# Attention outputs turned by VectorE's 32 by 32 block transposes instead of TensorE transposes

### What does this kernel compute?

```python
# block 0 (causal, gated by a condition)
qkv = (x @ Wqkv).reshape(b, t, 3, H, hd).transpose(2, 0, 3, 1, 4)
scores = jnp.einsum('bhqd,bhkd->bhqk', q, k) * scale
scores = jnp.where(causal, scores, -jnp.inf)
attn = jax.nn.softmax(scores, axis=-1)
out = jnp.einsum('bhqk,bhkd->bhqd', attn, v)
out = out.transpose(0, 2, 1, 3).reshape(b, t, c)
x = x + gt_a[:, None, :] * (out @ Wproj + bproj)
h = gelu(xm @ W1 + b1)
x = x + gt_m[:, None, :] * (h @ W2 + b2)
# block 1 (no causal mask, a padding mask, no gates)
scores = jnp.where(key_padding_mask[:, None, None, :], -jnp.inf, jnp.einsum('blhd,bmhd->bhlm', q, k) / scale)
attn_out = jnp.einsum('bhlm,bmhd->blhd', softmax(scores), v).reshape(B, L, D)
x = x + attn_out @ wo.T + bo
x = x + gelu(normed @ w1.T + b1) @ w2.T + b2
```

### Which lines change?

PE's transposes of o_sb and attn are gone, and so are ACT's copies of o_bank. The products of two head groups now lie side by side in o_bank; DVE turns the whole bank with one block transpose (each 32 by 32 block by itself) into `turned`, takes the reciprocals and multiplies into `packed`, and turns that back into `attnT_full`. The heads come out in another order of rows, so the rows of the projection weights and the bias of v are permuted on the host. ACT makes the high part from SBUF, POOL the low part (before on DVE); ACT copies the projection's result out of PSUM and POOL adds the bias (before both in one DVE pass). The projection stands at slots 12 and 14 (before 14 and 15), DVE's normalisation of the rows at 9 (before 7), and POOL's split of the second layer's attention weights one feed-forward step earlier.

```diff
-SLOT = {"q": (0, 1), "negmaxT": 1, "k": (3, 5), "v": (6, 7), "oT": (8, 9), "attnT": 11, "xT": 12, "proj": (14, 15)}
+SLOT = {"q": (0, 1), "negmaxT": 1, "k": (3, 5), "v": (6, 7), "xT": 12, "proj": (12, 14)}
+TURN, SCALED, TURN_BACK, ATTN_HIGH, PROJ_OUT = (14, 6), (0, 7), (2, 8), 9, 15
...
+        turned = o_flat[:, 0:H * T // 4].rearrange("p (f k n) -> p f k n", f=NF, n=32)
+        attnT_full = o_flat[:, H * T // 4:][:, 0:NF * T].rearrange("p (f n) -> p f n", f=NF)
...
# PE, attend
-                wait(pe, o_copied, g.count(NG, r))
+                wait(pe, o_turned, g.count(NF, r // 2))
+                at = r % 2 * T
...
-                        last = mm(o_bank[32 * j:32 * j + 32, lo:T], v_sb[:, g.mod(VBUFS), kt, h, :],
+                        last = mm(o_bank[32 * j:32 * j + 32, at + lo:at + T], v_sb[:, g.mod(VBUFS), kt, h, :],
...
# PE, step
-                        for r in range(NG):
-                            last = transpose(bank[:, r * P:(r + 1) * P], o_sb[:, gd.mod(2), r, i * P:(i + 1) * P],
-                                             ident[:])
-                        last.then_inc(oT_ready, 1)
...
-                        for f in range(NF):
-                            for i in range(NT):
-                                last = transpose(bank[:, f * T + i * P:f * T + (i + 1) * P],
-                                                 attn[:, i, f * P:(f + 1) * P], ident[:])
-                        last.then_inc(attnT_ready, 1)
...
# ACT
-                    activation(o_sb[:, g.mod(2), r, :], o_bank[:, 0:T], ACT.Copy).then_inc(o_copied, 1)
...
-                        activation(attnT[:, 0], g_bank[0][:].rearrange("p (f n) -> p f n", f=NF), ACT.Copy)\
-                            .then_inc(attnT_hi, 1)
+                        activation(attnT[:, 0], attnT_full, ACT.Copy).then_inc(attnT_hi, 1)
+                    if s == PROJ_OUT and d.within(B):
+                        act.wait_ge(proj_ready, gd.count(1, 1))
+                        wait(act, x_added, gd.count(1))
+                        activation(y_sb[:], g_bank[0][:].rearrange("p (i n) -> p i n", i=NT), ACT.Copy)\
+                            .then_inc(y_copied, 1)
...
# DVE
-                        v.reciprocal(rsum[:, i], o[:, :, HD]).then_inc(rsum_ready, 1)
-                        dve.wait_ge(rsum_ready, gd.count(2, i + 1))
-                        v.tensor_tensor(attn[:, i].rearrange("p (h n) -> p h n", n=HD), o[:, :, 0:HD],
-                                        rsum[:, i].unsqueeze(2).to_broadcast((P, H, HD)), ALU.mult)\
-                            .then_inc(attn_ready, 1)
...
-                        v.tensor_tensor(attnT[:, 1], g_bank[0][:].rearrange("p (f n) -> p f n", f=NF), attnT[:, 0],
-                                        ALU.subtract).then_inc(attnT_lo, 1)
...
-                        v.tensor_tensor(y_sb[:], g_bank[0][:].rearrange("p (i n) -> p i n", i=NT),
-                                        bias_rows[:, layer].unsqueeze(1).to_broadcast((P, NT, D)), ALU.add)\
-                            .then_inc(y_copied, 1)
...
+            def turn(g, f):
+                dve.wait_ge(pv_done, g.count(NG, 2 * f + 2))
+                wait(dve, attn_ready, g.count(NF, f - 1))
+                v.transpose(turned[:, f].rearrange("p k n -> p (k n)"), o_bank[:]).then_inc(o_turned, 1)
+
+            def scale(g, f):
+                dve.wait_ge(o_turned, g.count(NF, f + 1))
+                v.reciprocal(rsum[:, f], turned[:, f, :, HD]).then_inc(rsum_ready, 1)
+                dve.wait_ge(rsum_ready, g.count(NF, f + 1))
+                wait(dve, attnT_ready, g.count(NF, f - 1))
...
+                v.tensor_tensor(packed[:, f].rearrange("p (q e d) -> p e q d", e=2, d=HD),
+                                turned[:, f, :, 0:HD].rearrange("p (e q) d -> p e q d", e=2),
+                                rsum[:, f].rearrange("p (e q) -> p e q", e=2).unsqueeze(3)
+                                .to_broadcast((P, 2, T // 32, HD)), ALU.mult).then_inc(attn_ready, 1)
+
+            def turn_back(g, f):
+                dve.wait_ge(attn_ready, g.count(NF, f + 1))
+                wait(dve, attnT_lo, g.count(1))
+                v.transpose(attnT_full[:, f], packed[:, f]).then_inc(attnT_ready, 1)
...
# POOL
+            def attention_low(g):
+                pool.wait_ge(attnT_hi, g.count(1, 1))
+                g_.tensor_tensor(attnT[:, 1], attnT_full, attnT[:, 0], ALU.subtract).then_inc(attnT_lo, 1)
+
+            def biased(layer, g):
+                pool.wait_ge(y_copied, g.count(1, 1))
...
+                g_.tensor_tensor(y_sb[:], y_sb[:], bias_rows[:, layer].unsqueeze(1).to_broadcast((P, NT, D)),
+                                 ALU.add).then_inc(y_biased, 1)
...
-                if layer == 0 and t.const == 3:
+                if layer == 0 and t.const == 2:
                     for f in range(NF):
                         pool.wait_ge(wa_high, 2 + f)
                         g_.tensor_tensor(wa[:, 1, f], wa_raw[1][:, f], wa[:, 0, f], ALU.subtract).then_inc(wa_split, 1)
```

More of the change, by code:

```diff
@@ L158, in build @@
         rsum = sb("rsum", [P, 2, H])
-        attn = sb("attn", [P, NT, D])
+        packed = sb("packed", [P, NF, D])
         attnT = sb("attnT", [P, 2, NF, T], f32r)
@@ L184, in build @@
         bv_wide = in_probs(NF * P).rearrange("p (f n) -> p f n", f=NF)
-        gates = attn[0:B].rearrange("p i n -> p (i n)")
+        gates = packed[0:B].rearrange("p i n -> p (i n)")
         ada0 = probs_flat[:, 0:NF * 6 * D].rearrange("p (f n) -> p f n", f=NF)
@@ L277, in build @@
         pv_done = sem("pv_done")
-        o_copied = sem("o_copied")
-        oT_ready = sem("oT_ready")
+        o_turned = sem("o_turned")
         rsum_ready = sem("rsum_ready")
@@ L286, in build @@
         y_copied = sem("y_copied")
+        y_biased = sem("y_biased")
         y_gated = sem("y_gated")
@@ L489, in _ @@
                 if layer == 0:
-                    sp.wait_ge(y_copied, B)
+                    sp.wait_ge(y_biased, B)
                     sp.dma_start(bias_rows[:, 0], row("b2_0").to_broadcast((P, D))).then_inc(bias_loaded, 16)
@@ L507, in _ @@
                         if c.const == 0:
-                            sp.wait_ge(o_copied, NG * B)
+                            sp.wait_ge(o_turned, NF * B)
                             sp.wait_ge(m_xmT, 2)
@@ L578, in _ @@
             USES = [("q", 1, 1, q_lo, 1), ("negmaxT", 0, 3, negmaxT_copied, 1), ("k", 0, 1, k_lo, 1),
-                    ("v", 1, 1, v_copied, 1), ("oT0", 0, 4, attn_ready, 2), ("oT1", 1, 4, attn_ready, 2),
-                    ("attnT", 0, 4, attnT_lo, 1), ("xT", 1, 0, xm_high, 1), ("proj", 0, 4, y_copied, 1)]
+                    ("v", 1, 1, v_copied, 1), ("xT", 1, 0, xm_high, 1), ("proj", 0, 4, y_copied, 1)]
             BANK_OF = {u[0]: u[1] for u in USES}
@@ L593, in take @@
                         g = in_layer(layer, when)
-                        pe.wait_ge(emptied, g.count(each, 1 if user == "oT0" else each))
+                        pe.wait_ge(emptied, g.count(each, each))
                         return g_bank[which]
@@ L712, in step @@
                             last.then_inc(v_ready, 1)
[L713 to L717, removed]
-                        for r in range(NG):
-                            last = transpose(bank[:, r * P:(r + 1) * P], o_sb[:, gd.mod(2), r, i * P:(i + 1) * P],
-                                             ident[:])
-                        last.then_inc(oT_ready, 1)
-                    if s == SLOT["attnT"] and d.within(B):
-                        pe.wait_ge(attn_ready, gd.count(2, 2))
-                        bank = take(layer, t, "attnT")
-                        for f in range(NF):
-                            for i in range(NT):
-                                last = transpose(bank[:, f * T + i * P:f * T + (i + 1) * P],
-                                                 attn[:, i, f * P:(f + 1) * P], ident[:])
-                        last.then_inc(attnT_ready, 1)
                     if s in SLOT["proj"] and d.within(B):
@@ L913, in step @@
                             .then_inc(v_copied, 1)
-                    if s == SLOT["attnT"] and d.within(B):
-                        act.wait_ge(attnT_ready, gd.count(1, 1))
+                    if s == ATTN_HIGH and d.within(B):
+                        act.wait_ge(attnT_ready, gd.count(NF, NF))
                         wait(act, proj_ready, gd.count(1))
-                        activation(attnT[:, 0], g_bank[0][:].rearrange("p (f n) -> p f n", f=NF), ACT.Copy)\
-                            .then_inc(attnT_hi, 1)
+                        if gd.const == 0:
+                            act.wait_ge(mask_stored, 16)
+                        activation(attnT[:, 0], attnT_full, ACT.Copy).then_inc(attnT_hi, 1)
[4 more added lines that the diff above has]
+                            .then_inc(y_copied, 1)
                     if s in (SLOT["xT"], SLOT["xT"] + 1) and n.within(B):
@@ L929, in step @@
```

(63 more changed lines are left out.)

### Where does the old version spend its time?

The page is one execution under the profiler, slowest core; times in us unless marked ns, Lnnn a source line. Parts: engine busy times, 40 slices in busy tenths (PEclk is TensorE's granted clock), DMA queues, the critical chain, the costliest instruction groups (busy, mean ns, idle before and its releaser), DMA issues.

```text
span 1141.2 us, 24601 instructions
## 1 busy us (share of the span) xinstructions
PE 1077.1 (94%) x8972; PEld 943.2 (83%) x8972; DVE 787.0 (69%) x2379; ACT 614.0 (54%) x1239; POOL 262.5 (23%) x269
## 2 busy tenths in 40 slices
PE   3869999999999998999998999999999988999998
PEld 3768898988987687899887788888888767988997
DVE  5467888888886566655647778787787755566553
ACT  1146666666665634443433777777777764344431
POOL 5111131221323334223411111211112221121111
PEclk9779999999998999999997999999999988999999
DMA  7656877667671010000058649465574400010001
GB/s 217 102 85 101 121 139 124 116 106 129 150 106 19 7 61 10 10 10 11 14 86 121 87 71 172 63 92 80 78 92 61 58 2 1 20 37 20 19 20 37
DMA packets 50832, 81.52 MB, mean 71 GB/s; under 512 B 8916, under 2 KB 23476, under 8 KB 49620
## 3 DMA queue, kind: packets, MB, share of 16 engines
q1 hardware_dynamic: 50232, 79.16, 40.0%
q10 hardware_dynamic: 480, 0.79, 0.6%
HBM read 22.64 MB, written 8.44 MB: 27 GB/s over the span
## 4 chain that ended last, share of the span: by engine, by line
PE 84%; DVE 5%; DMA 4%; issue 2%; ACT 2%; SPq 2%; ACTq 0%; POOL 0%; POOLq 0%; DVEq 0%
PE g_bank L573 15%; PE st_bank L573 14%; PE o_bank L661 9%; PE o_bank L573 8%; PE s_bank L573 8%; PE s_bank L628 6%; PE st_bank L647 5%; PE st_bank L641 4%; PE s_bank L624 3%; PE st_bank L643 3%; PE g_bank L719 2%; DMA k_stack<-qk_split 2%; SPq L430 1%; PE s_bank L771 1%; PE s_bank L625 1%
## 5 line engine op out<-in xcount | busy, mean ns | idle before, releaser
L860 ACT ACTIVATE probs<-st_bank 128x384 f32<-128x384 f32 (+1 forms) x512 | 274.1, 548 | 146.1 <-PE st_bank L643 82.7
L1154 DVE CUSTOM_DVE_ANT_0 s_bank<-s_bank,tri_wide 128x128 f32<-128x128 f32 (+1 forms) x512 | 170.2, 386 | 35.4 <-PE s_bank L625 34.2
L1160 DVE TENSOR_REDUCE maxima<-s_bank 128x2 f32<-128x512 f32 x256 | 168.3, 684 | 27.9 <-PE s_bank L628 27.3
L952 ACT ACTIVATE probs<-st_bank,cols 128x512 f32<-128x512 f32 x112 | 77.1, 689 | 202.3 <-PE st_bank L573 186.8
L573 PE MATMUL st_bank<-qk_split,q_stack 128*128 128x512 f32 x696 | 168.4, 400 | 4.9 <-ACT probs L952 4.0
L573 PEld LDWEIGHTS st_bank<-qk_split,q_stack 128*128 128x128 f32 x696 | 130.4, 190 | 37.7 <-ACT probs L952 5.4
L573 PE MATMUL g_bank<-xmT,wa 128*128 128x256 f32 x768 | 122.3, 299 | 4.8 <-POOL xmT L1355 4.8
L661 PE MATMUL o_bank<-probs,v_sb 128*32 128x256 f32 (+1 forms) x2048 | 125.7, 364 | 0.0
L628 PE MATMUL s_bank<-k_stack,q_stack 97*128 97x256 f32 x512 | 116.1, 312 | 6.5 <-DMA k_stack<-qk_split 2.7
L1355 POOL TENSOR_TENSOR xmT<-xm_full,xmT 128x512 fp32r<-128x512 f32 x32 | 42.3, 1322 | 321.4 <-ACT xmT L926 321.4
L573 PEld LDWEIGHTS g_bank<-xmT,wa 128*128 128x128 f32 x768 | 105.1, 200 | 5.8 <-issue 5.2
(11 more groups left out here) (121 smaller groups left out, 2143.4 us busy)
## 6 DMA issues: line engine op xcount, KB each, us to landing
q_stack<-qk_split SPq DMA_DIRECT2D x192, 128.0 KB, 4.6
k_stack<-qk_split SPq DMA_DIRECT2D x186, 128.0 KB, 6.1
gate_rows<-gate_dram SPq DMA_DIRECT2D x32, 128.0 KB, 3.4
w_dram<-w_in SPq DMA_DIRECT2D x8, 512.0 KB, 7.1
wm_f32r<-w_dram SPq DMA_DIRECT2D x4, 1024.0 KB, 10.1
out<-x_sb SPq DMA_DIRECT2D x8, 512.0 KB, 2.9
x_sb<-x_in SPq DMA_DIRECT2D x4, 512.0 KB, 7.0
q_stack<-q_stack SPq DMA_DIRECT2D x4, 384.0 KB
```

Source lines behind the costliest of these rows:

```text
L860: activation(probs[:, h % 8, 0:n], st_bank[h % 2][:, 0:n], ACT.Exp, scale=SCALE)\
L952: activation(h_of[b.const > 0][:, m % 2], h_bank(b, m)[:, :], ACT.Gelu, bias=cols[:, cb + m:cb + m + 1]).then_inc(m_gelu, 1)
L1154: last = v.tensor_tensor_reduce(out=bank[:, keys], in0=bank[:, keys], in1=tri_wide[:, T - (i + 1) * P:T], scale=1.0, scalar=LOWEST, op0=AL ...
L1160: v.reduce_max(maxima[:, gb.mod(2), :, slot], bank[:].rearrange("p (i n) -> p i n", n=T), AX.X).then_inc(max_done, 1)
```

### What were the times without the change?

| | |
|---|---|
| median of 3 runs | 1145.15 us (1138.78 to 1145.33) |
| the profiled execution | 1142.95 us, its span 1141.2 us |
| PE busy | 1077.1 us, 94% of the span |
| PE weight load busy | 943.2 us, 83% |
| DVE busy | 787.0 us, 69% |
| ACT busy | 614.0 us, 54% |
| POOL busy | 262.5 us, 23% |

### Faster or slower?

New time over old: 0.9862, so faster.

| | before | after |
|---|---|---|
| median, same chip | 1141.97 us (1138.17 to 1145.33, 4 runs) | 1127.05 us (1126.04 to 1130.71, 4 runs) |
| ratio of after to before | | 0.9862, 95% interval 0.9834 to 0.9891 |
| the profiled execution's span | 1141.2 us | 1124.9 us |

The kernel became 14.9 us faster.

A forecast was written before the change was run, and what follows sets the result against it. The prediction took PE's 20 us per batch as the bound: 1.85 us saved, 0.4 us allowed for waits, so 18.55 us and 46 us less over 32 batches. 1145 - 46 = 1099, said as 1102 us, range 1085 to 1132.

The forecast's parts named there:

- PE setting the pace: Steady attention: PE, busy all 20 us per batch, limits before; after, at about 18.15 us, it still exceeds DVE's 17.3.
- the sum: Whole kernel: 1145 us less 1.45 us per batch over 32 batches, 46 us, gives 1099 us; stated as 1102 us.
- the saving of PE: Attention: twelve PE transposes per batch removed, 39.9 + 19.4 = 59.3 us of busy time, 1.85 us per batch.
- the allowance of 0.4 us per batch: Attention: PE sometimes waits for a score bank or the longer chain to the projection; 18.55 us per batch instead of 18.15.
- the longer chain to the projection: Attention: turn, scale, turn back, ACT copy, POOL subtraction, projection two slots earlier; its waits share the 0.4 us per batch.
- the 1130 us of a slow block transpose: DVE's float32 block transposes at half rate: DVE needs 19.5 us per batch, kernel about 1130 us; no separate chance given.
- DVE's terms: DVE per batch: loses 0.69 and 0.685 us, gains 2.23 us of block transposes, net 0.86: 17.3 us layer 0, 17.1 layer 1.
- the rival by which they run at a half or a third of a pass's rate: DVE's block transposes: at a third, kernel near 1200 us; at half, about 1130. Chance of slower by over 1%: 0.06.
- far from full: Attention: POOL, busy under 5 us per batch, gains two 128x512 passes like its 1.3 us one and does not limit.

### Why was the forecast right in direction and three times too large?

**What made the kernel faster.** Two things. PE lost its twelve transposes per batch, and a batch takes 19.7 to 19.9 us in the mean instead of 20.2. And POOL's split of the second layer's attention weights no longer runs beside DVE's work: that one line alone, put into the kernel before, took it from 1144.4 to 1139.3 us. The measured gain of 14.9 us is thus about 5 us of weight split and 10 us of transposes.

**Where the rest went, the main cause.** The forecast had PE setting the pace before (it does: busy for 20.00 of 20 us) and went on having it set the pace after. It does not. Each batch's q and k are written to stacked operands of the scores (q_stack, k_stack) by six DMAs each, one row of loads in SyncE's queue, and the next step's scores wait for the last k_stack load. Before, that load landed 0.87 us ahead of those scores in the batch looked at, so the wait was not seen. The saved PE time lay behind the start of the row of loads, and PE then stood waiting at the start of the step: the first score starts 0.09 us after the landing (243.50 and 243.41 us). With the k_stack loads cut to a sixteenth the kernel after takes 1112.3 us instead of 1127.1, while the kernel before goes only from 1143.6 to 1141.1 us. Nine of the twelve transposes left out of the kernel before, with nothing put in their place, gave 1127.5 us with the full loads and 1111.7 us with cut ones. So the loads hold 15 to 16 us.

**Which steps failed.** Two terms of the sum. The first is the saving of PE, put at 59.3 us, 1.85 us per batch; it was 39 us, 1.22 us per batch (next paragraph). The second is the allowance of 0.4 us per batch, 13 us in all, for waits on a score bank or on the longer chain to the projection. The limits that came up behind PE took 30 us together, 0.9 us per batch: 15 us for the k_stack loads, a wait that the forecast did not list, and 15 us for POOL's subtraction, which it listed in the chain but priced too low. The 5 us of the weight split, which the sum left out, go the other way. That the time still lies in the stated range is in part luck: the range reached up to 1132 us, near the 1130 us of a slow block transpose, and the transpose was not slow.

**PE's saving was mis-sized.** The forecast took the busy times of the transposes, 39.9 + 19.4 = 59.3 us, as time of PE's stream. The matmuls overlap: four transposes in a row held the stream for 0.44 us, 0.11 us each, where the profile gives 0.28 us as the duration of one and 0.154 us as its share of the busy time. With the k_stack loads cut in both, nine of twelve transposes left out took the kernel before from 1141.1 to 1111.7 us: 0.102 us each, 39 us for twelve in 32 batches. That is 20 us less than the term in the sum.

**DVE's terms were nearly right, their consequence was not complete.** The block transposes were estimated at 0.69 and 0.425 us and took 0.709 and 0.438 us: the rival by which they run at a half or a third of a pass's rate is out. Two passes grew that the forecast kept at their size: the normalisation from 407 to 775 ns in the mean, the multiplication from 425 to 633 ns. Both grow where POOL works beside them. Of a batch's two multiplications in layer 0 the one with POOL idle took 0.42 us (at 234.75 us) and the one that began in POOL's bias pass 0.77 us (at 245.02 us). In the timeline of the kernel after, the normalisations:

```profile
236.64 1.74 DVE L1081 TENSOR_SCALAR xn<-x_sb,mv,rstd 128x256 f32<-128x256 f32 x2
```

```profile
236.95 1.28 POOL L1324 TENSOR_TENSOR attnT<-o_sb,attnT 128x512 fp32r<-128x512 f32 x1 [5.05 <-ACT attnT L899]
```

POOL's pass ends at 238.23 us and the second DVE pass, which takes 0.4 us alone, ends at 238.38. DVE is busy for 18.25 of 20 us, which is 18 us per batch of 19.7, and not for 17.3 us as forecast. No cost in time is seen: with the normalisation at another slot, where it takes 405 ns, the kernel took 1128.95 against 1127.05 us with full loads, and 1108.9 against 1112.3 us with cut ones, each within the uncertainty. The Trainium skill, SBUF — State Buffer, section "Who interferes with whom", says that DVE and GpSimd share a pair of ports as an exclusive lock, taken by a tensor_scalar in its fast mode and, against a GpSimd instruction that reads SBUF, by a DVE instruction with two SBUF inputs. The trace agrees on the wait: 1.74 us for two normalisations, with an end 0.15 us behind POOL's, and 2.71 us for a subtraction with two SBUF inputs, of 0.69 us by itself, beside POOL's weight split. That the normalisation is in a fast mode does not show in its time: alone it takes 407 ns, and the multiplication of the same size 425 ns. Whether such a wait is on the path is another question. In the feed-forward part it was: moving the weight split out of the way gave 5 us. In the attention it was not seen to be.

**POOL was "far from full" and still on the path.** It is busy for 31% of the span. But its subtraction of 1.3 us stands between the copy and the projection, on an engine that works in order. With the k_stack loads cut, leaving it out took the kernel from 1112.3 to 1097.6 us. With full loads leaving it out moved 1127.1 to only 1125.3 us, within the uncertainty. That the pass costs time once the loads are out of the way is shown; that it does so through its place in the chain is argued, and only 3 us of it are seen as waits of PE for this pass. POOL also sits ahead of the loads in layer 0: its new bias pass comes before the addition to x, for which SyncE waits before it issues the row of loads. The loads began up to 1.70 us after q was ready, where it was 0.87 us before. It may be part of why a batch takes 19.7 us there; no run separates it.

**The sum as the runs give it.** From 1142 us: 39 us of PE and 5 us of weight split lead to 1098 us, and the kernel after with the k_stack loads cut and the subtraction left out takes 1097.6 us. That is the one test of the sum, and it is good to about 5 us. The way back up holds by construction, since each step is a difference between two runs: the subtraction on POOL gives 15 us, the k_stack loads another 15, and that is the kernel after. In the other order the subtraction is worth 2 us and the loads 28.

### What carries over to other kernels?

Before work is taken from the engine that sets the pace, measure the slack of every transfer that the next round waits for, from its landing to its first reader: here about 0.9 us per batch, and that bounds the gain however much work goes. It matters where in the round the work stood: what is saved behind the start of a transfer shortens the round only until the transfer is late. Ask also what the transfer's issue waits for, and whether the change puts work ahead of it. Price a removed matmul by the distance between the instructions around it, not by its busy time, and a pass handed to a slower engine by the chain in which it stands, not by how empty that engine is.

### What did the runs show of the hardware that was not expected?

- A float32 block transpose on DVE took as long as an ordinary pass of its size: 709 ns for 128x512 from PSUM, 438 ns for 128x256 from SBUF to SBUF, the latter between 428 and 451 ns in all its 64 passes. The one from PSUM took its 0.71 us at 242.29 us too, in the middle of a POOL pass (241.86 to 243.15 us), where a normalisation from SBUF to SBUF took up to 1420 ns beside such a pass.
- Two limits in a row hide each other. Taking POOL's subtraction away was worth 2 us with the loads in full and 15 us with them cut.
- A wait of PE for a DMA can stand in the profile as "issue" with no releaser: 0.39 us at 243.50 us, 0.09 us after the load had landed.
- Four PE transposes of 128x128 float32 took 0.44 us of PE's stream, 0.11 each, at a mean busy time of 281 ns for one.
